# The low half of p moved between the halves of the row maximum, in a masked attention kernel

**Trace summary.** One profiled execution on the slowest core, in us unless ns is written; L12 is line 12 of the kernel. 1 busy time (PEld: TensorE's weight loads), 2 busy tenths in 40 slices (PEclk: granted clock), 3 DMA queues, 4 the chain that ended last, 5 costly groups with the idle time before them and its releaser, 6 DMA issues.

```text
span 1815.7 us, 30311 instructions
## 1 busy us (share of the span) xinstructions
PE 1702.8 (94%) x10264; PEld 1013.7 (56%) x10264; DVE 1154.4 (64%) x2033; ACT 818.1 (45%) x858; POOL 140.8 (8%) x154
## 2 busy tenths in 40 slices
PE   5766999999999999999999999999999999999997
PEld 4533456645566555755567455664557655575554
DVE  5865886678756666466665566546665666646664
ACT  7344774546634444334344343343433534434432
POOL 1334442000000000000000000000000000000000
PEclk9887999999999999999999999999999999999999
DMA  6166985399935788158861778428882488816885
GB/s 243 70 133 185 234 225 131 90 220 255 263 83 131 204 211 210 41 139 209 210 159 41 184 202 221 109 75 197 215 210 66 123 192 218 209 44 148 224 215 118
DMA packets 568433, 302.28 MB, mean 166 GB/s; under 512 B 542912, under 2 KB 545472, under 8 KB 549952
## 3 DMA queue, kind: packets, MB, share of 16 engines
q1 hardware_dynamic: 546336, 149.19, 41.4%
q10 hardware_dynamic: 17856, 130.03, 20.8%
q0 software_dynamic: 4192, 22.55, 3.7%
HBM read 146.80 MB, written 18.87 MB: 91 GB/s over the span
## 4 chain that ended last, share of the span: by engine, by line
PE 74%; DMA 9%; issue 6%; DVE 5%; ACT 3%; POOL 2%; DVEq 0%; ACTq 0%; POOLq 0%; SPq 0%
PE yps L494 19%; PE yps L497 9%; PE work L483 9%; PE work L485 9%; PE work L484 9%; DMA pT<-p_sp 8%; PE work L413 4%; PE work L414 4%; PE work L415 4%; PE work L425 2%; PE work L426 2%; PE work L427 2%; DVE p_sp L995 1%; ACT p_sp L626 1%; ACT a L615 1%
## 5 line engine op out<-in xcount | busy, mean ns | idle before, releaser
L494 PE MATMUL yps<-vw,pT 128*128 128x512 f16 x2048 | 681.4, 384 | 54.2 <-DMA pT<-p_sp 54.2
L497 PE MATMUL yps<-vw,pT 128*128 128x256 f16 x2016 | 555.2, 275 | 0.0
L615 ACT ACTIVATE a<-a,shift,kappa 128x2048 f32<-128x2048 f32 x128 | 268.1, 2094 | 578.9 <-DVE shift L986 578.9
L978 DVE CUSTOM_DVE_ANT_0 a<-work,bias 128x1024 f32<-128x1024 f32 x256 | 311.3, 1224 | 291.2 <-PE work L485 253.6
L483 PE MATMUL work<-kT,qT 128*128 128x512 f16 x1024 | 388.9, 380 | 6.6 <-DVE half_max L978 6.6
L484 PE MATMUL work<-kT,qT 128*128 128x512 f16 x1024 | 388.7, 380 | 0.0
L485 PE MATMUL work<-kT,qT 128*128 128x512 f16 x1024 | 388.6, 379 | 0.0
L494 PEld LDWEIGHTS yps<-vw,pT 128*128 128x128 f16 x2048 | 202.3, 99 | 307.2 <-issue 69.5
L626 ACT ACTIVATE p_sp<-a 128x2048 f16<-128x2048 f32 x128 | 244.6, 1911 | 79.4 <-DMA pT<-p_sp 49.1
L995 DVE TENSOR_TENSOR p_sp<-a,p_sp 128x2048 f16<-128x2048 f32 x112 | 256.1, 2286 | 4.2 <-ACT p_sp L626 1.2
L497 PEld LDWEIGHTS yps<-vw,pT 128*128 128x128 f16 x2016 | 199.3, 99 | 34.1
(11 more groups left out here) (114 smaller groups left out, 1784.3 us busy)
## 6 DMA issues: line engine op xcount, KB each, us to landing
bias<-bias_dram ACTq DMA_DIRECT2D x104, 1024.0 KB, 5.0
raw<-in_adj_dram ACTq DMA_DIRECT2D x20, 1024.0 KB, 5.4
bias_dram<-bias POOLq DMA_DIRECT2D x16, 1024.0 KB, 5.3
raw<-in_adj_dram SPq DMA_DIRECT2D x4, 1024.0 KB, 8.4
pT<-p_sp SPq DMA_TRANSPOSE x256, 4.7
vw<-in_L_gnn_Wq_dram SPq DMA_DIRECT2D x4, 512.0 KB, 6.7
a<-in_L_gnn_Wk_dram SPq DMA_DIRECT2D x4, 512.0 KB, 9.9
pT<-in_L_gnn_Wv_dram SPq DMA_DIRECT2D x4, 512.0 KB, 13.3
```

The source lines that it names most:

```text
L494: pe.matmul(yps[:, u, :], pT[:, u, 0, m, :], vw[:, m, :, :].rearrange("p s d -> p (s d)"), start=(m == 0), stop=False)
L497: last = pe.matmul(yps[:, u, D:2 * D], pT[:, u, 1, m, :], vw[:, m, 0, :], start=False, stop=(m == T - 1))
L615: act.activation(a[:, u, :], a[:, u, :], ACT.Exp, bias=shift[:, u:u + 1], scale=kappa[:, 0:1], accum_out=row_sum[:, u:u + 1])
L978: dve.tensor_tensor_reduce(a[:, u, cols], work[:, 2 * half:2 * half + 2, :].rearrange("p b n -> p (b n)"), bias[:, u, cols], 1.0, MASKED, ...
```

**Starting point.**

- median of 3 runs: 1821.16 us (1811.89 to 1822.8)
- profiled execution: 1817.23 us, span 1815.7 us
- granted TensorE clock, mean: 0.976
- TensorE matmul busy: 1702.8 us (94%)
- VectorE busy: 1154.4 us (64%)
- ScalarE busy: 818.1 us (45%)
- GpSimd busy: 140.8 us (8%)

**Computes.**

```python
def _L0_gnn_ref(x, spatial_encoding, edge_encoding, Wq, Wk, Wv, Wout):
    H = 8
    n, d = x.shape                      # 2048, 256
    h = Wq.shape[1] // d                # 8 heads
    q = (x @ Wq).reshape(h, n, d)
    k = (x @ Wk).reshape(h, n, d)
    v = (x @ Wv).reshape(h, n, d)
    a = jnp.einsum('hnd,hmd->hnm', q, k) * d ** (-0.5)
    a = a + spatial_encoding + edge_encoding
    mask = spatial_encoding == 0.0
    a = jnp.where(mask, -1000000.0, a)
    a = jax.nn.softmax(a, axis=-1)
    a = jnp.where(mask, 0.0, a)
    out = jnp.einsum('hnm,hmd->hnd', a, v)
    out = out.transpose(1, 0, 2).reshape(n, h * d)
    return out @ Wout

h = jnp.maximum(_layernorm(x, axis=-1), 0.0)
x = x + _L0_gnn_ref(h, adj, adj, L0_gnn_Wq, L0_gnn_Wk, L0_gnn_Wv, L0_gnn_Wout)
```

**Patch.** GpSimd scales no adjacency; ScalarE scales tile 0 in four parts between the last v units, tile 1 behind them, and tile 2 behind the first high half. ScalarE's queue issues the loads of tiles 2 and 3. GpSimd makes the low halves of four tiles, not two, ahead of the row scales of the next head. From the second head on, VectorE makes the low half of tile t+1 between the two halves of the maximum of tile t+2; at a head's start it makes tile 0's behind four of the eight v groups. TensorE's sum of Wout's squares stands behind the q and k projections, and the steps of its scale behind VectorE's q and k units.

```diff
-            for u in range(2):
-                sp.wait_ge(pool_scaled, u + 1)
-                sp.wait_ge(mask_made, u + 1)
-                sp.dma_start(raw[:, u, :], adj_t[1, u]).then_inc(raw_loaded[u], 16)
...
             row_scales(0)
-            pool.wait_ge(scales_ready, 1)
-            scale_adj(0)
-            scale_adj(1)
             store_bias(0, 0, 1)
-            scale_adj(2)
             load_x(1)
             two_tiles(0)
+            two_tiles(1)
             row_scales(1)
-            with pool.Fori(1, 6) as c:
+            with pool.Fori(2, 6) as c:
                 two_tiles(c)
...
                     pairs(h, 0, T // 2 - 1)
-                    sum_wo(h + 1)
                     pe.wait_ge(xT_turned, 16 * h + 16)
                     project_qk_pair(h + 1, 0)
                 apply(h, T // 2 - 1, 0, last)
                 if not last:
                     project_qk(h + 1, 1)
+                    sum_wo(h + 1)
                 apply(h, T // 2 - 1, 1, last)
...
+            def bias_part(n):
+                cols = 2 * n
+                act.activation(bias[:, 0, 2 * R * n:2 * R * n + 2 * R].rearrange("p (c r) -> p c r", c=2),
+                               raw[:, 0, :].rearrange("p (r c) -> p c r", c=H)[:, cols:cols + 2, :], ACT.Copy,
+                               scale=s_bias[:, 0:1]).then_inc(adj_part, 1)
...
             wo_high(0)
-            units_v(0, VF[2:])
+            act.wait_ge(scales_ready, 1)
+            act.wait_ge(raw_loaded[0], 16)
+            for n in range(4):
+                units_v(0, VF[2 + n:3 + n])
+                bias_part(n)
+            act.wait_ge(adj_part, 4)
+            act.sem_inc(adj_scaled, 1)
+            units_v(0, VF[6:])
+            bias_tile(0, 0, 1)
+            load_raw(0, 1, 0, 1)
             exp(0, 0, 0)
             split_p(0, 0, 0, 0)
+            load_raw(0, 1, 1, 2)
+            bias_tile(0, 1, 0)
             exp(0, 1, 1)
...
-            def softmax_shift(kind, h, t, i, u):
+            def softmax_shift(kind, h, t, i, u, low=None):
...
                 for half in range(2):
+                    if half == 1 and low is not None:
+                        low()
                     dve.wait_ge(bank_filled, use + 2 * half + 2)
...
-            def split_p(kind, h, t, i, u):
+            def low_part(h, t, i, u):
+                dve.wait_ge(p_hi_ready, T * h + t + 1)
+                dve.wait_ge(lo_turned[u], 16 * (T // 2 * h + i))
+                dve.tensor_tensor(p_lo[u], a[:, u, :], p_hi, ALU.subtract).then_inc(p_split, 1)
+
+            def sum_up(h, t, u):
                 g = T * h + t
-                if kind != "first":
-                    dve.wait_ge(p_hi_ready, g + 1)
-                    dve.wait_ge(lo_turned[u], 16 * (T // 2 * h + i))
-                    dve.tensor_tensor(p_lo[u], a[:, u, :], p_hi, ALU.subtract).then_inc(p_split, 1)
...
                 units_qk(h)
+                wo_scale(h)
                 update_y(h - 1, T - 1, 1)
                 wo_low(h)
                 softmax_shift(kind, h, 0, 0, 0)
-                units_v(h, VF)
-                split_p(kind, h, 0, 0, 0)
+                units_v(h, VF[0:4])
+                low_part(h, 0, 0, 0)
+                sum_up(h, 0, 0)
+                units_v(h, VF[4:])
                 softmax_shift(kind, h, 1, 0, 1)
...
-                    softmax_shift(kind, h, t + 2, i + 1, u)
+                    if kind == "first":
+                        softmax_shift(kind, h, t + 2, i + 1, u)
+                    else:
+                        softmax_shift(kind, h, t + 2, i + 1, u, lambda: low_part(h, t + 1, i + u, 1 - u))
...
-                split_p(kind, h, T - 1, T // 2 - 1, 1)
+                if kind != "first":
+                    low_part(h, T - 1, T // 2 - 1, 1)
+                sum_up(h, T - 1, 1)
                 if kind != "last":
                     units_qk_pair(h + 1, 0)
-                    wo_scale(h + 1)
```

**After the run.** The changed kernel takes 1748.83 us (median of 4 runs, 1746.52 to 1756.77), the kernel before 1819.28 us (4 runs, 1811.89 to 1822.8).

A forecast was written before the change was run, and what follows sets the result against it. TensorE was taken to bound the kernel, busy in 1702.8 of 1815.7 us, so only its waits could be won. The terms 20 + 4 + 14 + 11 = 49 us, from about 1818, gave 1769 us, range 1754 to 1788.

The forecast's parts named there:

- Row scales, 20 us expected: First head: tile 2's low half no longer waits behind GpSimd's row scales; 17.3 us wait and about 3 us lower-clock matmuls go.
- Start of the kernel, net 4 us expected: First head: VectorE, freed of GpSimd's adjacency scaling, gives back about 7 us; ScalarE's scaling of tile 1 loses 3 us.
- Sums, 14 us expected: Heads' ends: seven of eight TensorE waits at the sums of squares, about 14 us, go with the sum behind the projections.
- Low half, 11 us expected: Heads: p's low half comes about 3 us earlier per tile, shift 0.9 us later; 11 of 19.7 us transpose waits back.
- The feared way to a slower kernel: Transposes' queue is late, later shift starves units and scores: head-0 gain eaten, 0.3 us lost per tile, 1830 us; held unlikely.

**Why the prediction was wrong.**

The direction was right, and the first-head stall and the sums were the right places. The time was 20 us too high. The measured outcome is this: against 1819 us the kernel takes 1749 us, by removing 48.4 us of TensorE's idle time and, with it, 19.6 us of busy time of the same 10264 matmuls (busy 1702.8 us before, 1683.2 us after), which had run partly at a lower granted clock behind idle times (mean clock 0.976 before, 0.994 after). The largest single causes are TensorE's waits for a sum of squares at the ends of seven heads (22.2 us lost when that sum alone was put back, 22.9 us gained when it alone was moved) and GpSimd's row scales ahead of tile 2's low half (17.7 us lost when they were put back, with TensorE's wait of 17.3 us back as well). Each of these three whole times is known to some 6 to 9 us.

**Row scales, 20 us expected: right.** The forecast was that tile 2's low half, made at 140.53 us though its input was out at about 118, would no longer wait for the statistics, and TensorE's longest wait, 17.3 us, would go. The traces gain 18.1 us between tiles 1 and 2 and 1.8 us more by tile 3, 19.9 us in all. With the row scales put back alone, the wait was again 17.3 us, and 19.8 us were lost over the same tiles.

**Start of the kernel, net 4 us expected: wrong in size and in cause.** The forecast gave 7 us back to VectorE, which GpSimd's scaling slowed, and took 3 us for tile 1's scaling by ScalarE. The first apply gained 10.8 us, of which 8.9 us are idle time of TensorE (44.6 us up to the first y before, 35.6 after). VectorE did get its time: two low halves of Wv took 5.46 and 4.66 us before, 1.28 and 1.27 us after, and 5.46 and 4.67 us with the scaling put back on GpSimd. But none of it reached the softmax. VectorE then waited for ScalarE's scaled adjacency, and tile 0's shift came at 90.79 us, 2.9 us later than before (87.94): the 3 us lost were real, the 7 us gained were not on the path. GpSimd, no longer scaling tile 2, took up the low half at once, so this started at 95.44 us against 96.22. What made the time was its transpose: 13.8 us from issue to landing before, 4.53 us after. In the kernel before a load of 1 MB of adjacency is issued 0.1 us behind it, in the changed kernel 2.05 us behind it (101.66 against 99.61 us). With that load alone issued 2.1 us later in the kernel before, the transpose landed in 4.91 us and the first y came 9.6 us earlier. The Trainium skill, "DMA: Bandwidth & Descriptors", section "Queues, rings and completion order", says that a DMA engine takes its queues in turn and changes only between packets. The profile page of the kernel before has the queue that carries the transposes with 149.19 MB in 546336 packets and the one of the loads with 130.03 MB in 17856, so small packets would take turns with large ones. That would fit the late landing; whether the turns are the reason was not tried.

**Sums, 14 us expected: the place right, the term mis-sized.** The waits there fell by 14.8 us, as forecast. The seven ends of heads gained 21.9 us, and 24.4 us with the sum moved alone, where six of the seven are the same to 0.01 us. At the end of head 2 and of head 3 TensorE had waited 1.98 us each; behind the one the granted clock was 0.50 and then 0.65 in windows of 2 us and the end gained 4.02 us, behind the other it was 1.00 and the end gained 2.40 us. Four of the seven ends (heads 0, 1, 2 and 4) have 1.9 to 2.1 us less busy time of TensorE from tile 13 to tile 15 after the change, the other three 0.4 us each. The forecast counted the wait and nothing behind it.

**Low half, 11 us expected: near in the sum by luck, for the wrong tiles.** It said that the low half would come about 3 us earlier in each tile and give back 11 us of the 19.7 us of transpose waits outside the first head. Those waits fell by only 4.4 us (to 21.4 - 6.1 = 15.3). All that no other term counts, 11.7 us, lies mostly at the starts of heads (-2.1, 0.8, 1.2, 5.6, 2.4, 3.6 and 0.5 us for heads 1 to 7), and is again partly clock: at the start of head 4 a wait of 3.48 us before was followed by a spell at 0.50 to 0.56 of the clock, and 5.6 us were gained between head 3's last tile and head 4's third. With VectorE's low half put back alone the kernel lost 10.6 us by the ratios and 19.5 us by the medians, so the size of this part is not well fixed. In the middle of a head the earlier low half gains nothing: a tile takes 10.38 us in both, since TensorE has no gap there. Alone on the kernel before, the move brought 6.2 us (2.4 to 10.0), and it has a price that the forecast saw but didn't charge: a shift later by 0.9 us raised the waits at the sums from 15.5 to 18.9 us. With the sum behind the projections nobody waits for those squares, so that part of the price is gone.

**The step that failed.** Two terms of the sum were too small. The sums' term counted seven waits, 14 us, and put the spell at the lower clock behind them at nothing: the ends gained 21.9 us. The start's term, 4 us, followed VectorE and left out the landing of the first low half's transpose: the start gained 10.8 us. The terms 20 + 4 + 14 + 11 = 49 stand against 19.9 + 10.8 + 21.9 + 11.7 in the traces, and against 3.7 us between tiles 3 and 13 of the first head that no term foresaw: 68.0 us. The cause of these 3.7 us stays open; with VectorE's low half put back, which leaves the first head's instructions as they are, 5.1 us were lost between the same tiles, so such a difference comes without a change there too. Told by kind, the forecast had 46 us in waits and the traces have 48.4, which is luck, as the start's waits gave more and the transposes outside the first head less than was forecast (4.4 us where 11 were). In clock it had 3 us, for one stall, and the traces have 19.6 us of busy time. The range's low end, 1754 us, left no room for that. The Trainium skill, "TensorE: Matmul & The Clock Gate", Part 1, describes the clock as gated between 1.2 and 2.4 GHz by how busy TensorE has lately been; the trace agrees, with a granted clock of 0.50 in the 2 us behind that wait of 3.48 us and 1.00 some 6 us later. The feared way to a slower kernel, transposes late for another reason than the low half, was a real mechanism here, but it worked for the change: the load was issued 2.05 us behind the transpose and not 0.1 us, which the forecast had not counted on.

**What to carry to other kernels.**

A wait of TensorE costs its own length and, behind some waits, a spell at the lower clock: look at the granted clock of the microseconds behind each wait (0.50 behind one wait of 1.98 us, 1.00 behind another), and compare the busy time of the same matmuls, 19.6 us apart here, before adding up waits. Put a result that TensorE must wait for behind work that it can already do, as the sum behind the projections. When a short transfer is on the path, look at what is issued right behind it on the other queues: 2 us of delay for a 1 MB load was worth 9.6 us of the first tile.

**What the runs showed of the hardware that was not expected.**

- A transpose of 128 x 2048 float16 took 4.5 to 4.9 us from issue to landing when a 1 MB load came about 2 us behind it, and 12.95 to 13.8 us when the load came 0.1 us behind it. In the one window where only that load was moved the difference was 8.9 us.
- An idle time of TensorE of the same length, 1.98 us, was followed by a fall of the granted clock to 0.50 at the ends of two heads and not at those of three others; the end of the head gained 4.0 to 4.1 us or 2.4 us with the wait gone.
- VectorE's low half of Wv (128 x 1024, a scaled tensor less another, both in SBUF) took 5.46 and 4.67 us beside GpSimd's scaling and 1.27 us without it. The Trainium skill, "GPSIMD Engine Reference", section "1. Specifications", says that GpSimd shares its ways into SBUF with VectorE and that they get in each other's way when a VectorE instruction has two inputs in SBUF; these rows agree.
